# Two operands of the attention product split into high and low parts, and their product in six passes

## What was changed

From the fifth graph on, ACT copies the bank of `gt` and both banks of transposed probabilities into float32r tiles (the high parts), DVE subtracts each high part from its bank into a second float32r tile (the low parts), and the product is made of high x high, low x high and high x low for each half of the sum, six matmuls for two. Before, ACT copied gt and bank bE, and DVE copied bank bD. The existing function that the product now calls:

```diff
--- before.py
+++ after.py
@@ -1410,6 +1410,8 @@
         psi, gts = sb("psi", [N + 1, MP]), [sb(f"gt{i}", [P, MC, N]) for i in range(2)]
         nmax, psum_, rsum = (sb(n, [P, LC]) for n in ("nmax", "psum_row", "rsum"))
         prob, probt = sb("prob", [P, LC, MP]), sb("prob_t", [P, MC, D])
+        gt_parts = [[sb(f"gt_{part}{i}", [P, MC, N], F32R) for part in ("hi", "lo")] for i in range(2)]
+        probt_parts = [sb(f"prob_t_{part}", [P, MC, D], F32R) for part in ("hi", "lo")]
         zt = sb("zt", [N, D])
         x1 = [sb(f"x1_{i}", [N, QUAD, D]) for i in range(2)]
         st2, mv2 = sb("stats2", [N, 6]), sb("mv2", [N, 2])
@@ -1426,7 +1428,7 @@
         L = {n: sem("a_" + n) for n in (
             "h1", "hid", "out", "xo", "ph", "g", "phi", "gp", "psi_ps", "gt_ps", "psi", "gt", "f0", "f1",
             "max0", "max1", "exp0", "exp1", "rsum", "scaled", "pt0", "pt1", "ptc0", "ptc1", "wy", "z", "uz", "x1",
-            "stats", "aggr", "eps", "rstd", "shift")}
+            "stats", "aggr", "eps", "rstd", "shift", "gt_hi", "pt_hi0", "pt_hi1")}
         M = {n: sem("b_" + n) for n in (
             "turned", "kept",
             "h", "sq_l", "diag_l", "diag_g", "dist", "exp", "mix", "pow", "chain", "ones", "high")}
@@ -1522,6 +1524,7 @@
                     n = t * QUAD + (i + 1)
                     m = t * QUAD + i
                     begun = isinstance(t, int) and t == 0
+                    plain = m < QUAD
                     xo = xos[i % 2]
                     if s == 0:
                         if not (begun and i == 0):
@@ -1574,8 +1577,12 @@
                                 pe.wait_ge(L["gt"], n + 1 if begun else n)
                                 if first:
                                     pe.wait_ge(L["xo"], t * QUAD + (i + 2))
-                            last = nc.tensor.matmul(bB[0:N, :], gts[i % 2][:, mc, :], probt[:, mc, :],
-                                                    start=(mc == 0), stop=(mc == MC - 1))
+                            if plain:
+                                last = nc.tensor.matmul(bB[0:N, :], gts[i % 2][:, mc, :], probt[:, mc, :],
+                                                        start=(mc == 0), stop=(mc == MC - 1))
+                            else:
+                                last = three(bB[0:N, :], [part[:, mc, :] for part in gt_parts[i % 2]],
+                                             [part[:, mc, :] for part in probt_parts], mc == 0, mc == MC - 1)
                         last.then_inc(L["wy"], 1)
                     else:
                         pe.wait_ge(L["z"], n)
@@ -1696,6 +1703,7 @@
                 def layer1(t, i, s):
 
                     n = t * QUAD + (i + 1)
+                    plain = n <= QUAD
                     if s == 0:
                         act.wait_ge(L["h1"], n)
                         A(hid[:, :], bA[0:HID, 0:N], ACT.Relu, bias=b1[:, 0:1]).then_inc(L["hid"], 1)
@@ -1703,7 +1711,11 @@
                         act.wait_ge(L["psi_ps"], n)
                         A(psi[:, :], bA[0:N + 1, 0:MP], ACT.Copy).then_inc(L["psi"], 1)
                         act.wait_ge(L["gt_ps"], n)
-                        A(gts[i % 2][:, :, :], bB[:, 0:MC * N].rearrange("p (c n) -> p c n", c=MC), ACT.Copy).then_inc(L["gt"], 1)
+                        gt_bank = bB[:, 0:MC * N].rearrange("p (c n) -> p c n", c=MC)
+                        if plain:
+                            A(gts[i % 2][:, :, :], gt_bank, ACT.Copy).then_inc(L["gt"], 1)
+                        else:
+                            A(gt_parts[i % 2][0][:, :, :], gt_bank, ACT.Copy).then_inc(L["gt_hi"], 1)
                     elif s == 4:
                         for c in range(LC):
                             if c % 2 == 0:
@@ -1712,8 +1724,13 @@
                                     bias=nmax[:, c:c + 1], accum_out=psum_[:, c:c + 1])
                             ins.then_inc(L["exp0" if c < 2 else "exp1"], 1)
                     elif s == 5:
-                        act.wait_ge(L["pt1"], n)
-                        A(probt[:, 1, :], bE[:, :], ACT.Copy).then_inc(L["ptc1"], 1)
+                        if plain:
+                            act.wait_ge(L["pt1"], n)
+                            A(probt[:, 1, :], bE[:, :], ACT.Copy).then_inc(L["ptc1"], 1)
+                        else:
+                            for mc, bk in enumerate((bD, bE)):
+                                act.wait_ge(L[f"pt{mc}"], n)
+                                A(probt_parts[0][:, mc, :], bk[:, :], ACT.Copy).then_inc(L[f"pt_hi{mc}"], 1)
 
                 def layer2(p, t):
 
@@ -1820,6 +1838,10 @@
                         dve.wait_ge(L["g"], n)
                         V.tensor_reduce(gp[:, :], (rot[0] if begun else bD)[:, :].rearrange("p (m a) -> p m a", a=2), AX.X, ALU.max)\
                             .then_inc(L["gp"], 1)
+                    elif s == 3 and not plain:
+                        dve.wait_ge(L["gt_hi"], n - QUAD)
+                        V.tensor_tensor(gt_parts[i % 2][1][:, :, :], bB[:, 0:MC * N].rearrange("p (c n) -> p c n", c=MC),
+                                        gt_parts[i % 2][0][:, :, :], ALU.subtract).then_inc(L["gt"], 1)
                     elif s == 4:
                         for k, bk in enumerate((bD, bE)):
                             dve.wait_ge(L[f"f{k}"], n)
@@ -1834,8 +1856,14 @@
                             ins = V.tensor_scalar(prob[:, c, :], prob[:, c, :], rsum[:, c:c + 1], None, ALU.mult)
                         ins.then_inc(L["scaled"], 1)
                     elif s == 5:
-                        dve.wait_ge(L["pt0"], n)
-                        V.tensor_copy(probt[:, 0, :], bD[:, :]).then_inc(L["ptc0"], 1)
+                        if plain:
+                            dve.wait_ge(L["pt0"], n)
+                            V.tensor_copy(probt[:, 0, :], bD[:, :]).then_inc(L["ptc0"], 1)
+                        else:
+                            for mc, bk in enumerate((bD, bE)):
+                                dve.wait_ge(L[f"pt_hi{mc}"], n - QUAD)
+                                V.tensor_tensor(probt_parts[1][:, mc, :], bk[:, :], probt_parts[0][:, mc, :], ALU.subtract)\
+                                    .then_inc(L[f"ptc{mc}"], 1)
                     elif s == 6:
                         dve.wait_ge(L["wy"], n)
                         V.scalar_tensor_tensor(zt[:, :], bB[0:N, :], bn[:, 6:7], xo[0:N, :], ALU.add, ALU.add)\
```

## The program it belongs to

```python
g_x = _maxpool2(_pw_conv(x, g_w, g_b)).transpose(0, 2, 1)
theta_x = _pw_conv(x, th_w, th_b).transpose(0, 2, 1)
phi_x = _maxpool2(_pw_conv(x, ph_w, ph_b))
f = jnp.einsum('blc,bcm->blm', theta_x, phi_x)
f_div_C = jax.nn.softmax(f, axis=-1)                                   # 512 x 256 per graph
y = jnp.einsum('blm,bmc->blc', f_div_C, g_x).transpose(0, 2, 1)
w_y = _pw_conv(y, wo_w, wo_b)
...
z = w_y + x
return jnp.einsum('nv,bvd->bnd', U, z) + z
```

## Baseline

| | |
|---|---|
| time, median of 3 runs | 778.71 us (778.63 to 778.75) |
| the profiled execution's own time | 778.97 us |
| its span on the slowest core | 777.2 us (773.6 to 777.2 over the cores) |
| PE busy | 705.5 us (91%) |
| DVE busy | 596.8 us (77%) |
| ACT busy | 415.6 us (53%) |
| L1577, prob_t times gt | 64 records, 602 ns each, 30.7 us |

### Its profile

The page is one execution under the profiler, slowest core; times in us unless marked ns, Lnnn a source line. Parts: engine busy times, 40 slices in busy tenths (PEclk is TensorE's granted clock), DMA queues, the critical chain, the costliest instruction groups (busy, mean ns, idle before and its releaser), DMA issues. The chain is left out here.

```text
span 777.2 us, 16171 instructions; the slowest of 8 cores (773.6 to 777.2 us)
## 1 busy us (share of the span) xinstructions
PE 705.5 (91%) x4699; PEld 538.3 (69%) x4699; DVE 596.8 (77%) x3688; ACT 415.6 (53%) x1425; POOL 128.0 (16%) x360
## 2 busy tenths in 40 slices
PE   7999999999999999797956688999999999999797
PEld 5777777778888999665535455677657775776485
DVE  7999999999999999999998766645764577457415
ACT  4777777777777777768650034432433244324221
POOL 2222222323223333322210000000000000000000
PEclk9999999999999999989986899999999999999999
DMA  8900000000000000011000110000020002100101
GB/s 165 202 3 2 1 3 2 2 3 1 3 2 3 2 2 3 2 55 55 1 1 1 47 56 0 1 1 1 0 80 23 1 0 72 32 1 0 52 1 51
DMA packets 11218, 18.10 MB, mean 23 GB/s; under 512 B 2441, under 2 KB 3075, under 8 KB 11131
## 3 DMA queue, kind: packets, MB, share of 16 engines
q1 hardware_dynamic: 11131, 17.07, 8.6%
HBM read 13.14 MB, written 3.93 MB: 22 GB/s over the span
## 5 line engine op out<-in xcount | busy, mean ns | idle before, releaser
L81 PE MATMUL hh_warm<-idle 128*128 128x256 bf16 x712 | 137.9, 275 | 0.0
L216 POOL TENSOR_TENSOR hh_c_norm<-hh_c_s,half_power 120x1 f32<-120x1 f32 x118 | 64.7, 549 | 178.8 <-DVE junk L538 178.8
L81 PEld LDWEIGHTS hh_warm<-idle 128*128 128x128 bf16 x712 | 70.3, 99 | 3.4
L289 PEld LDWEIGHTS hh_y<-mat_a,hh_c_xcol 120*120 120x120 f32 x236 | 33.6, 180 | 18.7 <-issue 15.0
L258 PEld LDWEIGHTS hh_matrix<-u_row,vn_row 120*66 120x66 f32 (+26 forms) x236 | 26.8, 146 | 28.1 <-issue 14.3
L271 PE MATMUL lap_d<-r_row,vn_row 120*66 120x120 f32 (+27 forms) x236 | 45.4, 274 | 0.0
L1497 POOL TENSOR_TENSOR rs<-ve,half_power 120x1 f32<-120x1 f32 x16 | 8.8, 548 | 222.5 <-DVE ve L1854 222.5
L258 PE MATMUL hh_matrix<-u_row,vn_row 120*118 120x118 f32 (+58 forms) x236 | 36.6, 235 | 9.6 <-DVE u_row L585 5.4
L289 PE MATMUL hh_y<-mat_a,hh_c_xcol 120*120 120x119 f32 (+58 forms) x236 | 43.8, 266 | 0.8 <-ACT hh_c_xcol L422 0.5
L712 DVE SCALAR_TENSOR_TENSOR pivot_table<-q_inv,fold_noff,pivot_table 120x16 f32<-120x16 f32 x236 | 44.3, 229 | 0.0
L1749 ACT ACTIVATE z_t<-bank 128x480 f32<-128x480 f32 x32 | 18.0, 575 | 48.7 <-PE bank L1617 24.1
(11 more groups left out here) (500 smaller groups left out, 2101.7 us busy)
## 6 DMA issues: line engine op xcount, KB each, us to landing
front_x<-in_x SPq DMA_DIRECT2D x1, 3840.0 KB, 24.8
x<-in_x SPq DMA_DIRECT2D x16, 240.0 KB, 4.5
out<-x SPq DMA_DIRECT2D x16, 240.0 KB, 2.6
raw<-in_L_gnn_W_lang SPq DMA_DIRECT2D x1, 1024.0 KB, 8.4
raw<-in_L_gnn_W_grav SPq DMA_DIRECT2D x1, 1024.0 KB, 11.3
raw<-in_L_gnn_W_O SPq DMA_DIRECT2D x1, 1024.0 KB, 7.0
raw<-in_L_gnn_W_V SPq DMA_DIRECT2D x1, 1024.0 KB, 5.5
w<-in_L_gnn_W SPq DMA_DIRECT2D x2, 256.0 KB, 25.9
```

The lines of the kernel that those rows point to most:

```text
L81: nc.tensor.matmul(bank[:, 0:WARM_COLUMNS], idle[:, 0:P], idle[:, 0:WARM_COLUMNS], start=True, stop=True)
L216: G.tensor_tensor(c["norm"][:, :], c["s2"][:, :], keep.half_power[0:N, 1:2], ALU.pow).then_inc(hh["norm"], 1)
L289: nc.tensor.matmul(ps_y[0:N, rest], xcol, mat[:, rest], start=True, stop=True).then_inc(hh["y"], 1)
```

## On the chip

New time over old: 0.9982, so close to no change.

The kernel takes 777.14 us after the change (median of 15 runs, 776.91 to 777.58) against 778.63 us before (15 runs), 1.49 us less. The ratio of the runs is 0.9982, with a 95% interval of 0.9974 to 0.9990: faster, by 0.18%. (Executions in which the cores of one die ran at a lower granted clock are left out of the ratio.) The profiled execution after took 776.96 us, its span 775.2 us.

What follows compares the result with a forecast made beforehand. The prediction took TensorE to bound the stretch where the change acts. 4.0 us saved there minus 1.8 us given back made 2.2 us faster: 776.5 us, range 774.4 to 779.0.

Steps and rivals of the forecast that it cites:

- TensorE bound, 0.33 us per graph, 4.0 us in all: Product of gt and transposed probabilities: six passes take 1.39 us against 1.72, so twelve graphs take 4.0 us off TensorE.
- this gain comes off the end almost whole: Where the change acts: TensorE time removed shortens the kernel almost fully, as long as no new wait replaces it.
- 1.8 us are given back: Copies and subtractions ahead of the product: added latency costs 0.6 us per quad, three times, out of the 4.0 gained.
- the later probabilities: Slots with only short transposes before the product: subtraction follows copy, so one graph in four loses about 0.4 us.
- VectorE's longer queue: VectorE's instruction list: the added subtractions cost about 0.2 us once per quad.
- within 0.2%: Whole kernel: outcome band of a time changed by no more than 0.2%, chance 0.19.
- faster by over 0.2%: Whole kernel: outcome band of a time reduced by more than 0.2%, chance 0.64.
- The way to the slower side: VectorE waiting on ScalarE delays maxima, residuals, second layer 0.5 us per graph: 6 us lost, about 780.7; slower-band chance 0.17.

## Afterwards

### Why the prediction came near in direction and size, and had the losses in the wrong places

**The main cause.** The change gains because TensorE sets the time of the main phase and the product got cheaper: 1.39 us in six float32r passes against 1.72 us in two float32 matmuls, 0.32 us less in each of 12 graphs, 3.9 us. The kernel became 1.49 us faster (778.63 to 777.14 us).

Two stretches of the main phase hold the 12 changed products, and their medians over the eight cores of one profiled execution price each part. The long stretch, with 11 of the products, goes from the phase's first w x hid product to the last graph's scores: 268.46 us before, 266.86 after. The short one goes from there to the next transposes of the mix (the weighted sum of the two similarity matrices, `work_a`): 11.69 us before, 12.06 after. Together they are 1.2 us shorter. The rest of the 1.49 us isn't from the product: in the profiled executions a later stretch with unchanged instructions, part of it at a lower clock, took 32.54 us on the slowest core before and 32.23 after (last section).

So 2.6 us of the 3.9 don't arrive, and two things take nearly all of them. First, in one slot of each quad the product isn't what the end waits for, and its 0.33 us turn into idle time, three times: 1.0 us. Secondly, one VectorE instruction, the 0.40 us subtraction that makes gt's low part, stands in VectorE's list ahead of the row maxima. It costs 1.1 to 1.2 us in the long stretch (266.86 us; 265.75 without it, 265.63 with it moved behind the maxima) and 0.3 us in the short one (12.06, 11.75, 11.74). With that one instruction moved and nothing left out the kernel took 775.61 us.

**TensorE bound, 0.33 us per graph, 4.0 us in all: right.** The prediction took the pace of a pass (0.232 us) from the kernel's own value product, of the same shape, and the trace after shows 1.39 to 1.40 us for six. With the six passes and no low parts at all the long stretch took 265.65 us, 2.8 us less than before.

The Trainium skill, "TensorE: Matmul & The Clock Gate", section "Back-to-back issue gap", gives N / 2.4 + 2.5 ns for the isolated gap from one matmul to the next at full clock, 216 ns for 512 columns, and about 131 ns for a sustained stream of weight loads and matmuls. The float32r passes here took 232 ns at a granted clock of 1.00, more than either, so the measurement decides. An estimate from the page's 216 ns would have made the six passes worth 0.1 us more.

**That this gain comes off the end almost whole: the step that failed in part.** It holds in three slots of four. In the fourth, the slot with the mix, the next thing that TensorE needs is made by ScalarE and VectorE (copies and subtraction of the transposed h, then the mix), and that chain starts from transposes that run before the product. From the product with gram_g to the transposes of the mix it took 16.73 us before, 16.81 after, 16.75 with no low parts. The windows hid it: TensorE was busy 18.84 of 20 us there, and before the change it waited only 0.17 us for the mix, so it looked like its slot. The short wait was the sign. Where TensorE waits for another engine, however shortly, less work for TensorE ahead of the wait only makes the wait longer: 0.17 us became 0.50 us with the six passes and no low parts. It also makes a small delay cheap: with the copies and subtractions but the old product, the product in this slot started 0.31 us late and the mix only 0.05 us.

**That 1.8 us are given back, 1.2 by the later probabilities and 0.6 by VectorE's longer queue: near in sum, wrong in its parts.** Measured, 2.6 us don't arrive: 1.0 us that the prediction didn't count, as above; 1.4 us by the subtraction for gt, which was part of the 0.6 us; and 0.1 to 0.2 us by the probabilities, which were to cost 1.2. That the total came near is luck, since one term was too large and two were too small. It was near enough for the range, 774.4 to 779.0 us; but the change of 0.18% falls in the band "within 0.2%", to which the prediction gave 0.19, and not in "faster by over 0.2%", which had 0.64.

The probabilities were to be the larger part since copy and subtraction follow each other there and take 1.3 us of VectorE per graph (a copy of 0.68 us before). With the subtractions for the probabilities left out the long stretch was 266.77 us against 266.86, and the short one 12.00 against 12.06. In three slots of four TensorE has other pieces at that time. In the fourth, with gt's subtraction left out, TensorE waited 0.32 us for the probabilities as before (0.33 us): ScalarE had made the first high part while VectorE was at other work, and the second subtraction ran under the first three passes. So the product wasn't ready 0.7 to 1.3 us later there, as the prediction had it.

The subtraction for gt, a third of that work, costs about ten times as much. Behind it in VectorE's list stand the row maxima, which the exponentials and the next transposes of the probabilities wait for, and the addition to gram_l, which TensorE's product with ones waits for. That product started 0.29 us late once in each quad. VectorE runs its list in order in the traces here; so says the Trainium skill, "PSUM — Partial Sum Buffer", section "Engine vs sequencer instructions" (the queues of ScalarE and VectorE are strictly first in, first out), and the trace agrees: the last step of the statistics, gt_lo, the diagonal and the maxima follow each other from 534.33 to 536.98 us without a gap.

**The way to the slower side, 6 us lost as waits on ScalarE push back the row maxima and the second layer's chain at every graph: half of its mechanism came, at a quarter of its price.** The row maxima were pushed back, by 0.31 us at the place read; but by the 0.40 us subtraction itself, and not by a wait: VectorE waited 0.0 us for gt's high parts, and 3.7 us in all for those of the probabilities. It cost 1.4 us. With all the copies and subtractions but the old product the kernel took 779.58 us against 778.86 (ratio 1.0004, 0.9985 to 1.0022), and the two stretches were 1.4 and 0.4 us longer than before. That is the whole cost side of this change, 1.8 us, against 2.8 us that the six passes gain in the same stretches when no low part is made.

### What to carry to other kernels

When work moves from a full engine to one that has room, ask of each new instruction what stands behind it in that engine's list, not how long it takes: 0.40 us per graph ahead of the row maxima cost 1.4 us in the kernel, and 1.3 us per graph in front of the product, mostly covered by other pieces, cost 0.1 to 0.2 us. Place it where the engine waits for somebody else. And count the gain on the full engine only for the slots where its next step isn't already waiting, however shortly, for another engine; here one slot in four had such a wait and gained nothing.

### What the runs showed of the hardware that was not expected

The stretch from the first transposes of the mix behind the last graph's scores to the next product of ones and work_a has the same instructions in all kernels and takes either about 31.55 us or about 32.2 to 32.6 us, by core. In the profiled execution before the change three cores took 31.55 to 31.57 and five took longer, after it all eight took 32.2; with gt's subtraction left out all eight took 31.55 to 31.59, and with it moved behind the row maxima seven did. The windows of one core, core 0, first before and then after, shortly behind an idle time of TensorE of 2.0 and 2.4 us:

```profile
core 0: us, PE busy (x) PEld busy (x) DVE busy (x) ACT busy (x) POOL busy (x), PEclk, DMA share, GB/s
...
722.00:724.00 2.00, 2.00 (x8) 0.94 (x7) 0.79 (x2) 0.57 (x1) 0.00 (x0) 1.00 0.00 0
724.00:726.00 2.00, 2.00 (x5) 0.55 (x3) 1.23 (x6) 0.00 (x0) 0.55 (x1) 1.00 0.04 8
```

```profile
core 0: us, PE busy (x) PEld busy (x) DVE busy (x) ACT busy (x) POOL busy (x), PEclk, DMA share, GB/s
...
722.00:724.00 2.00, 2.00 (x3) 0.81 (x3) 1.29 (x2) 0.00 (x0) 0.00 (x0) 0.50 0.00 0
724.00:726.00 2.00, 2.00 (x5) 0.84 (x4) 1.26 (x7) 0.00 (x0) 0.55 (x1) 0.68 0.00 0
```

The granted clock is at its lower level (0.50, 1.2 GHz) for some 3 us after that idle time in one and not in the other, and this costs 0.7 to 1.0 us. It isn't the length of the idle time right ahead of the mix alone. This was 2.36 to 2.38 us after the change, where all eight cores had the drop, and just as long with gt's subtraction left out, where none had it; before the change it was only 2.03 us, and five cores had it. What decides it was not settled. In the comparison of before and after it accounts for some 0.3 of the 1.49 us: the slowest core of the profiled execution before had the drop too (32.54 us; 32.23 after). It also lies in the times of the other kernels, which is why the costs above are read from the two stretches ahead of it.
